# Third steps of rounds 6 to 8: mixing moved to right behind the scores, exponents moved to the head of ScalarE's step

## The chip, the cores and the metric

The kernel runs on the 8 cores of one Trainium2 chip. Each core takes one of the 8 sequences (512 tokens of 128 values) and computes one transformer layer for it; the cores exchange nothing. The metric is the device time of the slowest core, in microseconds (us), as the median of several runs. The kernel before takes 139.94 us (three runs, 139.62 to 140.47).

## The reference

Per sequence `x` (512 x 128):

```
h   = layernorm(x)
q   = rope(h @ Wq) / 8         # 16 heads of 64
k   = rope(h @ Wk);  v = h @ Wv            # one head of 64, shared by all query heads
sim = q k^T, masked causally;  attn = softmax(sim)
x   = x + concat_heads(attn @ v) @ Wo
t   = layernorm(x)
p   = softmax(t @ gate_w^T); the two best of 8 experts get weights that sum to 1
out_e = silu(t @ w_gate^T + 2 (t A1_e) B1_e) * (t @ w_up^T + 2 (t A3_e) B3_e)
x   = x + sum_e weight_e * (out_e @ w_down^T + 2 (out_e A2_e) B2_e)
```

The experts share `w_gate`, `w_up` and `w_down` and differ in rank-16 updates.

## The kernel before, in words

Each engine runs its own instruction stream, whose order is written out by hand; semaphores (`wait_ge`, `then_inc`) are the only ties between them. Nothing is planned at run time.

Attention is a loop over 32 steps, n = 0 to 31, in 8 rounds of 4 steps (`step_of`: r = n // 4, s = n % 4). A round takes four of the 16 heads for one half of the tokens: rounds r = 0 to 3 the first half, r = 4 to 7 the second. Step s takes 128 tokens (l = s // 2) and two heads (p = s % 2). The text counts rounds from 1, so rounds 6 to 8 are r = 5 to 7, and the third step is s = 2. In the second half a step sees 384 keys (s = 0, 1) or 512 (s = 2, 3).

What one step n passes through:

- **Scores** on TensorE (`score`, lines 1059 and 1061): two products for each of two heads into PSUM banks 0 and 1 or 2 and 3.
- **Maxima** on VectorE (`row_max`, line 536): for each head the masked maximum, and the negated scores written to `probs`. One step later `row_reciprocal` inverts the row sums.
- **Exponents** on ScalarE (`exponents`, line 864): for each head one activation with a row sum, in place on `probs`.
- **Turning** on TensorE (`turn_probs`, line 1073), two steps later: transposes of `probs` into PSUM. In the second half every step's turned blocks go to the same banks, 4 and 5, so the turning of step m waits for the copies of all steps before m (`probs_T_ready`), and for the exponents of step m.
- **Copy** on ScalarE (`copy_turned`, line 873), in the same step as the turning: PSUM to `probs_T`.
- **Mixing** on TensorE (`mix_values`, line 1089), in the third (p = 0) and fourth (p = 1) step of the following round: values times turned probabilities, 16 matmuls in the second half, in a 128 x 64 form, into PSUM bank 7. The third step's mixing waits for the copies of the round before up to its third step, and for the sum into `x` (`add_to_x`, line 557), which frees bank 7.

Work once per round stands around that: in the first step `project_queries` (line 1010) for the next round, in the second `project_heads` (line 1099) for the round two before, in the third `transpose_queries` (line 1041) for the next round. Those transposes feed `high_queries` on ScalarE (lines 848 and 849, two activations) and then `split_queries` on VectorE (lines 494 and 496), which subtracts the converted part. Neither is in the last round. VectorE's stream in the third step is `row_max`, `row_reciprocal`, `split_queries`; in round 6 the statistics of the first token half for the second layernorm follow (lines 411 to 423), and normalising them in the fourth step (lines 445 to 462). In the first step `scale_heads` (line 568) stands ahead of `row_max`. In round 8's third step TensorE also does the rank products of the experts (`rank_inputs`, lines 1130 to 1132, six matmuls).

In the third step of rounds 2 to 8 the order on TensorE is scores, transposes of queries (or rank products), turning of step n - 2, mixing; on ScalarE it is conversions of queries, copy of step n - 2, exponents of step n.

SP's queue carries, besides the loads and stores, the row inverses of each round through DRAM to all partitions (lines 270 to 279). GpSimd rotates queries and splits weights. After the loop TensorE finishes attention and runs the expert products.

The functions that the diff touches, and what calls them:

Of the kernel before, what the change touches and what calls it, by code (L numbers as in the profile page):

```python
# [38 lines left out]
COUPLES = PAIRS // 2  # L39
ROUNDS = HALVES * COUPLES  # L40
ROUND_STEPS = HT * 2
# [21 lines left out]
def step_of(n):  # L63

    r, s = divmod(n, ROUND_STEPS)
    l, p = divmod(s, 2)
    return r, s, l, p, HT * (r // COUPLES) + l


def seen_keys(i):  # L70
# [4 lines left out]
def half(a):  # L75

    return slice(a * HS, (a + 1) * HS)
# [6 lines left out]
def wait_reuse(engine, semaphore, count):  # L84

    if count > 0:
        engine.wait_ge(semaphore, count)


def layer(nc, x_dram, wkv_dram, wq_dram, wo_dram, gate_dram, down_drams, rope_dram, inv_dram, out_dram):  # L90
    with ExitStack() as ctx:
# [101 lines left out]
        def scores(n):  # L193

            r, s, l, p, i = step_of(n)
            if r < COUPLES:
                return psum[:, (n + 2) % 3, :].rearrange("p (h s) -> p h s", h=2)
            return psum[:, 2 * p:2 * p + 2, :]
# [613 lines left out]
        def _(act):  # L812
# [28 lines left out]
            def high_keys(a):  # L841
                act.wait_ge(k_turned, a + 1)
                nc.scalar.activation(k_hi[:, half(a)], kT_ps[a], ACT.Copy, scale=KEY_SCALE).then_inc(k_high, 1)

            def high_queries(r):
                q = q_split[r % 2]
                act.wait_ge(q_turned, r + 1)
                nc.scalar.activation(q[0:DH, 0, :], queries[0:DH, :], ACT.Copy).then_inc(q_high, 1)
                nc.scalar.activation(q[DH:P, 1, :], queries[DH:P, :], ACT.Copy).then_inc(q_high, 1)
# [7 lines left out]
            def exponents(n):  # L857

                r, s, l, p, i = step_of(n)
                wait_reuse(act, inv_ready, n - ROUND_STEPS + 1)  # L860
                for h in range(2):
                    act.wait_ge(max_ready, 2 * n + h + 1)
                    at = probs[s][:, h, 0:(i + 1) * P]
                    nc.scalar.activation(at, at, ACT.Exp, bias=neg_max[:, s, h:h + 1], scale=-1.0,  # L864
                                         accum_out=row_sum[:, s, h:h + 1]).then_inc(exp_done, 1)

            def copy_turned(m):

                r, s, l, p, i = step_of(m)
                if s == 0:  # L870
                    wait_reuse(act, heads_in_psum, r - 1)
                act.wait_ge(probs_turned, m + 1)
                nc.scalar.activation(  # L873
                    probs_T[r % 2][:, 2 * p:2 * p + 2, 0:i + 1, l * P:(l + 1) * P],
                    turned(m).rearrange("p h (j q) -> p h j q", q=P), ACT.Copy) \
                    .then_inc(probs_T_ready, 1)

            def copy_normalised(a):
                act.wait_ge(x2T_in_psum, a + 1)
                nc.scalar.activation(x2T[:, half(a)], x2T_ps[a], ACT.Copy).then_inc(x2T_ready, 1)  # L880
                nc.scalar.activation(x2_hi[:, half(a)], x2T_ps[a], ACT.Copy).then_inc(x2_high, 1)

            def copy_logits(a):
                act.wait_ge(scored, a + 1)
                nc.scalar.activation(logits[:, tiles(a), :].rearrange("p i e -> p (i e)"), logits_ps[a], ACT.Copy) \
                    .then_inc(logits_ready, 1)

            def high_ranks(a):

                wait_reuse(act, zm_ready, 4 * a)  # L890
                wait_reuse(act, zm_step_ready, 4 * a)
                for m in range(2):
                    act.wait_ge(z_in_psum, 2 * a + 2)
                    nc.scalar.activation(z_hi[m][:, :], z_ps[m], ACT.Copy).then_inc(z_high, 1)

            def copy_masks(a):
                act.wait_ge(mask_turned, a + 1)
                nc.scalar.activation(mask_T[:, a, 0:2, :].rearrange("p k s -> p (k s)"), mask_ps[a], ACT.Copy) \
                    .then_inc(mask_T_ready, 1)

            def share_ratio(a):
                act.wait_ge(gap_ready, a + 1)
                nc.scalar.activation(ratio[:, tiles(a)], gap[:, tiles(a)], ACT.Tanh, scale=0.5).then_inc(ratio_ready, 1)
# [40 lines left out]
            for n in range(STEPS):  # L944
                r, s, l, p, i = step_of(n)
                if n == 3:
                    high_keys(1)
                if n == 2 or (s == 2 and 1 <= r < ROUNDS - 1):
                    high_queries(r + 1)
                if s >= 2:  # L950
                    copy_turned(n - 2)
                exponents(n)
                if s < 2 and n >= 2:
                    copy_turned(n - 2)

                if r == COUPLES + 2 and s == 3:
                    copy_normalised(0)
                if r == COUPLES + 3 and s == 0:
                    copy_logits(0)
                if r == COUPLES + 3 and s == 2:  # L960
                    share_ratio(0)
                    high_ranks(0)
                if r == COUPLES + 3 and s == 3:
                    copy_masks(0)
# [34 lines left out]
        def _(pe):  # L999
# [77 lines left out]
            def mix_values(r, p):  # L1077

                a = r // COUPLES
                if p == 0:  # L1080

                    wait_reuse(pe, x_added, r)

                pe.wait_ge(probs_T_ready, ROUND_STEPS * r + ROUND_STEPS - 1 + p)
                last_chunk = HT * (a + 1) - 1
                for j in range(last_chunk + 1):
                    lo = max(0, j - HT * a) * P
                    for h in range(2):
                        last = nc.tensor.matmul(mixed[h * DH:(h + 1) * DH, p * HS + lo:(p + 1) * HS], v[:, j, :],  # L1089
                                                probs_T[r % 2][:, 2 * p + h, j, lo:HS], start=(j == 0),  # L1090
                                                stop=(j == last_chunk))
                if p == 1:
                    last.then_inc(heads_in_psum, 1)

            def project_heads(r):
                pe.wait_ge(heads_T_ready, r + 1)
                for l in range(HT):
                    for p in range(2):
                        last = nc.tensor.matmul(mixed[:, l * P:(l + 1) * P],  # L1099
                                                heads_T[:, (p * HT + l) * P:(p * HT + l + 1) * P],  # L1100
                                                wo[:, 2 * (r % COUPLES) + p, :], start=(p == 0), stop=(p == 1))
                last.then_inc(wo_done, 1)
# [151 lines left out]
            for n in range(STEPS):  # L1254
                r, s, l, p, i = step_of(n)
                if s == 0 and r >= 1:
                    pe.wait_ge(q_ready, r + 2)
                if n == 2:

                    pe.wait_ge(q_ready, 2)  # L1260

                    pe.wait_ge(late_q_copied, 1)
                score(n)
                if n == 1:
                    transpose_queries(1)
                if n == 3:
                    turn_keys(1)
                if r == 1 and s == 0:
                    pe.wait_ge(wq_loaded[2], 16)
                if s == 0 and 1 <= r < ROUNDS - 1:  # L1270
                    project_queries(r + 1)
                if s == 1 and r >= 2:
                    project_heads(r - 2)
                if s == 2 and 1 <= r < ROUNDS - 1:
                    transpose_queries(r + 1)
                if r == COUPLES + 3 and s == 2:
                    rank_inputs(0)
                if n >= 2:
                    turn_probs(n - 2)
                if n == ROUND_STEPS + 2:  # L1280
                    pe.wait_ge(wo_loaded, 16)

                    pe.wait_ge(late_k_copied, 1)
                    pe.wait_ge(v_ready, 2)
                if s == 2 and r >= 1:
                    mix_values(r - 1, 0)
                if s == 3 and r >= 1:
                    mix_values(r - 1, 1)

                if r == COUPLES + 2 and s == 3:  # L1290
                    turn_normalised(0)
                if r == COUPLES + 3 and s == 0:
                    score_experts(0)
                if r == COUPLES + 3 and s == 3:
                    turn_masks(0)
# [116 lines left out]
```

## Time and profile before

| | |
|---|---|
| median of three runs | 139.94 us (139.62 to 140.47) |
| profiled execution, its own time | 139.06 us |
| its span (slowest core, first to last instruction) | 137.2 us |
| spans of the 8 cores | 134.5 to 137.2 us |
| TensorE (PE) busy | 124.4 us, 91% |
| TensorE weight loads (PEld) busy | 105.5 us, 77% |
| VectorE (DVE) busy | 97.7 us, 71% |
| ScalarE (ACT) busy | 88.5 us, 64% |
| GpSimd (POOL) busy | 37.9 us, 28% |
| share of TensorE in the chain that ended last | 65% |

A profiled execution is recorded on the slowest core, here core 7. All positions are us from the start of its span. Matmuls are pipelined and their ends are modelled, so a busy TensorE is not one at its peak, and a short wait can lie inside a busy stretch. The chain that ended last is followed back from the last instruction, at each step to what released it or to the instruction before it on its engine. The granted clock of 1.00 means 2.4 GHz throughout a stretch.

### The profile page before, as it was taken

How to read it: one execution, taken by the hardware profiler on the slowest of the kernel's cores; microseconds unless marked ns; L12 is line 12 of the kernel's file. 1: busy time of each engine (PE TensorE's matmuls, PEld its weight loads, DVE VectorE, ACT ScalarE, POOL GpSimd, SP SyncE). 2: the span in 40 equal slices, each digit the busy share in tenths (PEclk: the TensorE clock that was granted, in tenths of full speed). 3: DMA queues.
4: the chain of work that ended last, by engine and by line, in shares of the span. 5: the costliest groups of instructions: out<-in, count | busy, mean ns of one | idle time of the engine just before them, and what ended most of it. 6: DMA issues, size and time to landing. Idle time of an engine off the chain costs nothing.

```text
span 137.2 us, 2799 instructions; the slowest of 8 cores (134.5 to 137.2 us)
## 1 busy us (share of the span) xinstructions
PE 124.4 (91%) x892; PEld 105.5 (77%) x892; DVE 97.7 (71%) x361; ACT 88.5 (64%) x241; POOL 37.9 (28%) x64
## 2 busy tenths in 40 slices
PE   5856779696998999999999999999999999999992
PEld 5635668575796877897798789779789998999881
DVE  0768879559696987969896668865337897369923
ACT  3214997867878889999778789689614771079010
POOL 5026901504118063062209900000542000640000
PEclk9999689999999999999999999999999999999999
DMA  3699300020201102002001100200110000000001
GB/s 108 189 306 296 105 2 5 23 56 1 76 5 45 32 4 76 5 1 76 2 1 41 43 0 1 79 5 1 40 37 5 0 0 0 0 0 5 19 22 41
DMA packets 9343, 6.02 MB, mean 44 GB/s; under 512 B 1264, under 2 KB 8432, under 8 KB 9328
## 3 DMA queue, kind: packets, MB, share of 16 engines
q1 hardware_dynamic: 8768, 5.45, 13.4%
q10 hardware_dynamic: 560, 0.39, 1.1%
q8 instruction: 7, 0.11, 0.4%
q14 instruction: 8, 0.07, 0.2%
HBM read 5.54 MB, written 0.29 MB: 43 GB/s over the span
## 4 chain that ended last, share of the span: by engine, by line
PE 65%; DVE 12%; DMA 10%; issue 4%; SPq 3%; POOL 3%; ACT 2%; DVEq 0%; ACTq 0%; POOLq 0%
PE psum L1089 12%; PE psum L1073 10%; PE psum L1130 7%; PE psum L1132 7%; PE psum L1131 7%; PE psum L1059 6%; DMA inv_wide<-inverses 5%; PE psum L1061 5%; PE psum L1099 3%; DVE probs L536 3%; PE psum L1041 2%; DMA x<-in_x 2%; DMA inverses<-inv_turned 2%; SPq L272 2%; ACT probs L864 2%
## 5 line engine op out<-in xcount | busy, mean ns | idle before, releaser
L864 ACT ACTIVATE probs<-probs,neg_max 128x128 f32<-128x128 f32 (+3 forms) x64 | 35.3, 555 | 7.3 <-DVE neg_max L536 7.2
L536 DVE CUSTOM_DVE_ANT_0 probs<-psum,mask 128x128 f32<-128x128 f32 (+3 forms) x64 | 28.7, 487 | 9.5 <-PE psum L1061 9.2
L1059 PE MATMUL psum<-k_hi,q_split 128*128 128x256 f32 (+2 forms) x64 | 23.6, 378 | 2.4 <-DVE q_split L487 1.4
L873 ACT ACTIVATE probs_T<-psum 128x256 f32<-128x256 f32 (+3 forms) x32 | 22.2, 694 | 4.3 <-PE psum L1073 4.0
L1073 PE MATMUL psum<-ident,probs 128*128 128x128 f32 x160 | 23.0, 275 | 0.4 <-ACT probs_T L873 0.3
L1089 PE MATMUL psum<-probs_T,v 128*64 128x256 f32 (+1 forms) x192 | 20.6, 352 | 0.0
L1061 PE MATMUL psum<-k_lo,q_split 128*128 128x256 f32 (+2 forms) x64 | 20.5, 331 | 0.0
L1073 PEld LDWEIGHTS psum<-ident,probs 128*128 128x128 f32 x160 | 18.7, 142 | 2.3 <-issue 1.1
L1089 PEld LDWEIGHTS psum<-probs_T,v 128*64 128x64 f32 x192 | 12.4, 136 | 7.1 <-issue 2.0
L1059 PEld LDWEIGHTS psum<-k_hi,q_split 128*128 128x128 f32 x64 | 12.6, 197 | 5.3 <-issue 3.7
L316 POOL TENSOR_TENSOR q_rot<-q_cos,q_sin 128x256 f32<-128x256 f32 x6 | 4.4, 727 | 36.2 <-DVE q_sin L477 36.2
L1061 PEld LDWEIGHTS psum<-k_lo,q_split 128*128 128x128 f32 x64 | 12.7, 198 | 0.4
L864 ACT ACTIVATION_READ_ACCUMULATOR probs<-probs,neg_max 128x1 f32 x64 | 12.2, 191 | 0.0
L381 POOL TENSOR_TENSOR zm_hi<-mask_T,z_hi 128x256 fp32r<-128x256 f32 x4 | 2.9, 732 | 30.9 <-DVE zm_lo L655 30.9
L910 ACT ACTIVATE gated<-psum 128x256 f32<-128x256 f32 x16 | 6.0, 384 | 7.0 <-PE psum L1132 6.7
L568 DVE TENSOR_TENSOR heads_T<-psum,inv_wide 128x512 f32<-128x512 f32 x8 | 5.5, 691 | 6.7 <-DMA inv_wide<-inverses 5.1
L663 DVE TENSOR_TENSOR hidden<-gated,psum 128x256 f32<-128x256 f32 x16 | 6.6, 418 | 3.1 <-ACT gated L910 3.1
L1041 PE MATMUL psum<-ident,q_rot 128*128 128x128 f32 x32 | 5.6, 301 | 3.5 <-POOL q_rot L317 3.3
L1010 PE MATMUL psum<-wq,xnT 128*128 128x256 f32 x32 | 8.3, 382 | 0.3 <-DMA wq<-in_wq 0.3
L1099 PE MATMUL psum<-wo,heads_T 128*128 128x128 f32 x64 | 8.5, 276 | 0.0
L1099 PEld LDWEIGHTS psum<-wo,heads_T 128*128 128x128 f32 x64 | 8.0, 191 | 0.1
L1041 PEld LDWEIGHTS psum<-ident,q_rot 128*128 128x128 f32 x32 | 3.8, 150 | 5.3 <-POOL q_rot L317 4.5
(167 smaller groups left out, 266.7 us busy)
## 6 DMA issues: line engine op xcount, KB each, us to landing
inv_wide<-inverses SPq DMA_DIRECT2D x16, 128.0 KB, 3.1
wo<-in_wo SPq DMA_DIRECT2D x1, 512.0 KB, 9.7
inverses<-inv_turned SPq DMA_DIRECT2D x32, 1.0 KB
wq<-in_wq SPq DMA_DIRECT2D x1, 256.0 KB, 5.8
w_gate<-in_w_gate SPq DMA_DIRECT2D x1, 256.0 KB, 8.1
w_up<-in_w_up SPq DMA_DIRECT2D x1, 256.0 KB, 8.3
b_gate<-in_b_gate SPq DMA_DIRECT2D x1, 256.0 KB, 8.5
b_up<-in_b_up SPq DMA_DIRECT2D x1, 256.0 KB, 8.2
```

The source lines that it names most:

```text
L536: nc.vector.tensor_tensor_reduce(out=probs[s][:, h, 0:(i + 1) * P], in0=scores(n)[:, h, 0:(i + 1) * P], in1=mask[:, S - (i + 1) * P:], sca ...
L864: nc.scalar.activation(at, at, ACT.Exp, bias=neg_max[:, s, h:h + 1], scale=-1.0, accum_out=row_sum[:, s, h:h + 1]).then_inc(exp_done, 1)
L873: nc.scalar.activation(probs_T[r % 2][:, 2 * p:2 * p + 2, 0:i + 1, l * P:(l + 1) * P], turned(m).rearrange("p h (j q) -> p h j q", q=P), A ...
L1041: last = nc.tensor.transpose(out, q_rot[:, 2 * s:2 * s + 2, :].rearrange("p h d -> p (h d)"), ident[:, :])
L1059: nc.tensor.matmul(out, q, k_hi[:, 0:seen_keys(i)], start=h == 0 or not together, stop=False, skip_group_check=True)
L1061: last = nc.tensor.matmul(out, q, k_lo[:, 0:seen_keys(i)], start=False, stop=h == 1 or not together, skip_group_check=True)
L1073: last = nc.tensor.transpose(turned(m)[:, h, j * P:(j + 1) * P], probs[s][:, h, j * P:(j + 1) * P], ident[:, :])
L1089: last = nc.tensor.matmul(mixed[h * DH:(h + 1) * DH, p * HS + lo:(p + 1) * HS], v[:, j, :], probs_T[r % 2][:, 2 * p + h, j, lo:HS], start= ...
L1099: last = nc.tensor.matmul(mixed[:, l * P:(l + 1) * P], heads_T[:, (p * HT + l) * P:(p * HT + l + 1) * P], wo[:, 2 * (r % COUPLES) + p, :], ...
L1130: nc.tensor.matmul(out, w_hi[n][:, at], hi, start=start, stop=False, **more)
L1131: nc.tensor.matmul(out, w_hi[n][:, at], lo, start=False, stop=False, **more)
L1132: return nc.tensor.matmul(out, w_lo[n][:, at], hi, start=False, stop=stop, **more)
```

## The change

In the third steps of rounds 6 to 8 TensorE calls `mix_values(r - 1, 0)` right behind the scores, ahead of the transposes of queries (rounds 6 and 7), of the rank products (round 8) and of the turning. In the same steps ScalarE calls `exponents(n)` ahead of the conversions of queries and of the copy of step n - 2. Calls, operands and semaphores are the same; only their place in the two streams differs.

```diff
@@ -65,6 +65,12 @@
...
+def mixed_first(n):
+
+    r, s = divmod(n, ROUND_STEPS)
+    return r > COUPLES and s == 2
...
@@ -945,11 +951,14 @@
                 if n == 3:
                     high_keys(1)
+                if mixed_first(n):
+                    exponents(n)
                 if n == 2 or (s == 2 and 1 <= r < ROUNDS - 1):
                     high_queries(r + 1)
                 if s >= 2:
                     copy_turned(n - 2)
-                exponents(n)
+                if not mixed_first(n):
+                    exponents(n)
                 if s < 2 and n >= 2:
                     copy_turned(n - 2)
...
@@ -1271,6 +1280,8 @@
                 if s == 1 and r >= 2:
                     project_heads(r - 2)
+                if mixed_first(n):
+                    mix_values(r - 1, 0)
                 if s == 2 and 1 <= r < ROUNDS - 1:
                     transpose_queries(r + 1)
...
@@ -1282,7 +1293,7 @@
...
-                if s == 2 and r >= 1:
+                if s == 2 and r >= 1 and not mixed_first(n):
                     mix_values(r - 1, 0)
                 if s == 3 and r >= 1:
                     mix_values(r - 1, 1)
```

## Rows read from the trace of the kernel before

**Rows 1.** Stretches: length, busy of PE, PEld, DVE, ACT, POOL; granted clock, DMA share, GB/s

```profile
13.70:17.10 3.40, 2.50 (x13) 2.24 (x14) 2.83 (x14) 3.33 (x15) 3.24 (x4) 0.70 0.33 111
52.70:100.30 47.60, 47.47 (x373) 38.49 (x369) 34.08 (x123) 38.61 (x85) 13.66 (x18) 1.00 0.09 27
68.16:73.08 4.92, 4.92 (x39) 4.77 (x37) 4.87 (x17) 3.67 (x10) 1.28 (x2) 1.00 0.01 1
100.30:134.50 34.20, 34.02 (x240) 31.40 (x238) 24.23 (x81) 14.05 (x42) 4.97 (x8) 1.00 0.02 5
```

**Rows 2.** Chain that ended last, round 7: start us, us, engine, tile, line, count

```profile
72.45 0.87 PE psum L1073 x8
...
74.25 0.44 PE psum L1041 x4
74.68 0.81 PE psum L1073 x6
75.50 1.67 PE psum L1089 x16
77.16 0.43 PE psum L1059
...
78.30 0.66 PE psum L1073 x6
...
80.62 0.37 PE psum L1113 x2
```

**Rows 3.** Timeline, weight loads, round 7's third step: start, duration, operation [idle before]

```profile
74.62 0.64 PEld L1073 LDWEIGHTS psum<-ident,probs 128*128 128x128 f32 x6 [0.17 <-issue]
...
75.43 1.49 PEld L1089 LDWEIGHTS psum<-probs_T,v 128*64 128x64 f32 x16 [0.17 <-issue]
```

**Rows 4.** Timeline, ScalarE, third and fourth step of round 7

```profile
73.50 1.01 ACT L873 ACTIVATE probs_T<-psum 128x1024 f32<-128x1024 f32 x1
...
74.72 0.59 ACT L848 ACTIVATE q_split<-psum 64x512 fp32r<-64x512 f32 x1 [0.21 <-PE psum L1041]
...
75.96 0.81 ACT L873 ACTIVATE probs_T<-psum 128x768 f32<-128x768 f32 x1
...
76.66 0.71 ACT L864 ACTIVATE probs<-probs,neg_max 128x512 f32<-128x512 f32 x1
...
77.98 0.19 ACT L864 ACTIVATION_READ_ACCUMULATOR probs<-probs,neg_max 128x1 f32 x1
...
78.99 0.81 ACT L873 ACTIVATE probs_T<-psum 128x768 f32<-128x768 f32 x1 [0.82 <-PE psum L1073]
```

**Rows 5.** Timeline, VectorE, second and third step of round 7

```profile
72.66 0.41 DVE L557 TENSOR_TENSOR x<-psum,x 128x256 f32<-128x256 f32 x1
...
74.29 0.69 DVE L536 CUSTOM_DVE_ANT_0 probs<-psum,mask 128x512 f32<-128x512 f32 x1 [1.22 <-PE psum L1061]
```

**Rows 6.** Timeline, ScalarE and weight loads, first two steps of round 7

```profile
69.83 0.62 ACT L864 ACTIVATE probs<-probs,neg_max 128x384 f32<-128x384 f32 x1 [1.01 <-DVE neg_max L536]
...
71.04 1.00 ACT L873 ACTIVATE probs_T<-psum 128x1024 f32<-128x1024 f32 x1
...
72.18 0.91 PEld L1073 LDWEIGHTS psum<-ident,probs 128*128 128x128 f32 x8
```

**Rows 7.** Timeline, VectorE, from round 6's third step to round 7's first

```profile
61.90 0.69 DVE L536 CUSTOM_DVE_ANT_0 probs<-psum,mask 128x512 f32<-128x512 f32 x1 [1.22 <-PE psum L1061]
...
63.32 0.68 DVE L494 TENSOR_TENSOR q_split<-psum,q_split 64x512 fp32r<-64x512 f32 x1
...
65.95 0.69 DVE L536 CUSTOM_DVE_ANT_0 probs<-psum,mask 128x512 f32<-128x512 f32 x1 [0.24 <-PE psum L1061]
...
69.17 0.56 DVE L536 CUSTOM_DVE_ANT_0 probs<-psum,mask 128x384 f32<-128x384 f32 x1
```

**Rows 8.** Chain that ended last, third and fourth step of round 8

```profile
86.74 0.12 PE psum L1130
...
90.90 0.66 PE psum L1073 x6
```

## Prediction, made before the changed kernel had run

> **What bounds the kernel now.** I read the busy time by stretch first. From 52.70 us, in round 5's third step, to 100.30 us, where the last mixing ends, TensorE is busy for 47.47 of 47.60 us at a granted clock of 1.00, and from there to 134.50 us for 34.02 of 34.20 [rows 1]. The reader should see that there is next to no idle TensorE time to win, and none behind the loop in which a loss could vanish: whatever makes TensorE stand still in rounds 6 to 8 moves the end of the kernel by as much.
>
> Next the chain of waits in the third and fourth step of round 7 (n = 26 and 27; round 6 looks the same). TensorE ends the scores of step 26 at 74.25, transposes queries until 74.69, turns step 24's probabilities in 0.81, mixes in 1.67, then scores and turns step 25 from 78.30 [rows 2]. Turning six blocks took 0.66 at 78.30, so 0.15 of the 0.81 is a wait; its weight loads begin at 74.62, and ScalarE's copy of step 23 ended at 73.50 + 1.01 = 74.51 [rows 2 to 4]. The load row calls the gap issue; I read it as the release by that copy, which came 0.11 earlier. If it is something else, the sum below stays, since ScalarE sets it. That wait, about 0.15 in rounds 6 and 7 each, is all that the new order can take off TensorE.
>
> Then ScalarE in the same steps: copy of step 23, two conversions of queries, copy of step 24 done at 75.96 + 0.81 = 76.77, and only then the exponents, which fall into TensorE's mixing and scoring. Before the copy at 78.99 it had been idle for 0.82 [rows 4]. So the copy of step 24, for which the turning of step 25 waits because all turned blocks share one PSUM buffer, is done 1.5 us ahead of need. The change spends exactly this lead.
>
> **The change, part by part, in rounds 6 and 7.** No instruction, transfer or semaphore is added, and no DMA is issued from the moved code; SP's and GpSimd's queues keep their order. The cost is in who waits.
>
> TensorE, round 7: mixing starts at 74.25. Its own waits are covered: the sum into x that it needs ended at 72.66 + 0.41 = 73.07 [rows 5], the copy of step 22 at 72.04 [rows 6]. It takes 1.67, of which 0.17 is a gap in the weight loads on entering the 128x64 form [rows 2, 3]. No row shows this form straight behind scores; the bounds are no gap and 0.17, and I take 0.17, since the load rows show it at the same change of form. That gives 75.92. Leaving the form costs 0.15 (0.37 for two transposes at 80.62, where four took 0.44), so the queries end at 75.92 + 0.15 + 0.44 = 76.51, step 24 is turned by 77.17, and the scores of step 27, at the 0.93 that those of step 26 took (from 72.45 + 0.87 = 73.32 to 74.25), end at 78.10, where they ended at 78.30 [rows 2]. TensorE is 0.20 ahead there.
>
> The Trainium skill, page "TensorEngine Tiling (Array Packing)", section "Tiling Modes", states that changing the tiling mode drains TensorE. By that rule the move saves no entry gap, which gives the 0.17 taken; were there no gap behind scores, the sum below would fall by only about 0.05 a round, since ScalarE then sets the pace. The trace agrees with a gap of 0.17 where the form changes behind transposes.
>
> ScalarE, round 7: VectorE's maxima start at 74.29 [rows 5]. In a 384-wide step exponents began 69.83 - 69.17 = 0.66 after the maxima did [rows 6, 7]; a 512-wide maximum is 0.69 instead of 0.56, so here 0.79, at 75.08. Two exponents and their sums occupy 76.66 to 78.17, less the 0.1 by which an instruction here overlaps the one before (76.66 against 76.77) [rows 4], so ScalarE is free at 76.49. The queries' conversions wait for the transposes (they started 74.72 - 74.69 = 0.03 behind them): 76.54. The pair lasts 75.96 - 74.72 = 1.24, so the copy of step 24 runs from 77.78 to 78.59. TensorE's weight loads followed the copy of step 23 by 0.11, so 78.70. A turning released that way ended at 75.50, which is 0.88 behind its first load, against 0.66 in the flow; it thus counts as started 0.22 behind the load, at 78.92 instead of 78.30 [rows 2 to 4]. TensorE loses **0.62 in round 7 and 0.62 in round 6**, the 0.15 won already subtracted. Both feeders of ScalarE (exponents done 76.49, queries transposed 76.51) arrive together, so one alone being wrong hardly helps. With releases of 0.03 to 0.14 and either entry gap I bound it at 0.5 to 0.75 a round.
>
> **What follows on VectorE between rounds 6 and 7.** VectorE's low part of the queries waits for ScalarE's conversion. Round 6 runs 12.39 us ahead of round 7 (maxima at 61.90 and 74.29), and there VectorE's low part started at 63.32 [rows 5, 7]; now the first conversion ends at 76.54 - 12.39 + 0.59 = 64.74, and 0.10 later VectorE starts, at 64.84, 1.52 late. Queued behind it are the statistics of x and the maxima of step 23, which had 0.24 idle ahead of them: they slip 1.28, from 65.95 to 67.23. From there VectorE has no slack (it is busy for 4.87 of 4.92 us from 68.16), and the maxima of step 24 slip from 69.17 to 70.45 [rows 1, 7], though their scores are only 0.62 late. ScalarE stood idle for 1.01 waiting for those maxima, and its copy of step 22 comes right behind their exponents: it moves from 71.04 to 72.32. TensorE's turning of step 23 waits for that copy; its loads began at 72.18, 0.14 behind its end, and move to 73.46, so it starts at 73.46 + 0.22 = 73.68 against 72.45 + 0.62 = 73.07 [rows 2, 6]. Another **0.61**. Round 7's third step has no statistics in it, and VectorE was idle for 1.22 before its maxima at 74.29 [rows 5], so there the lag ends. For this term the bounds are 0 (VectorE catches up) and 0.7.
>
> **Round 8** has no queries to convert. TensorE: 86.74 + 1.67 + 0.15, six products of 0.12 for the ranks in 0.70, turning of step 28 in 0.66: 89.92. ScalarE copies it 0.03 later for 0.81, to 90.76; loads at 90.87, started at 91.09 against 90.90 [rows 2, 4, 8]: **0.19**, bounds 0.1 and 0.35.
>
> **Sum:** 0.62 + 0.61 + 0.62 + 0.19 = 2.04 us. The profiled execution took 139.06 us (span 137.2 and 1.9 around it), which gives 141.1; the median of the runs, 139.94, lies 0.9 above it, and I set the forecast on the median: **142.0 us**. The bounds add up to 1.1 and 2.55, so 141.0 to 142.5.
>
> **The rivals.**
>
> *VectorE absorbs its lag.* Then 0.62 + 0.62 + 0.19 = 1.43, or 1.1 to 1.5: 141.4 us. For it: one sub-microsecond lag has several instructions in which to shrink. Against it: the 0.24 is the only idle time VectorE shows on that way [rows 7].
>
> *Not slower: the wait goes and nothing takes its place.* The mechanism is the wait of 0.15 for the copy of step 23, gone in rounds 6 and 7, and at best the 0.17 entry gap in three rounds: 0.30 to 0.81 less, 139.6 to 139.1 us. It decides at the release of step 25's turning: ScalarE's copy of step 24 would have to end by 78.10 - 0.22 - 0.11 = 77.77, which is where I have it starting. For it: ScalarE's 0.82 of idle time. Against it: exponents, conversions and copy stand in one queue and come to 3.5 us behind 75.08 by their own rows [rows 4].
>
> *The clock falls.* The pauses could bring TensorE's clock down. From 13.70 to 17.10 us it was busy for only 2.50 of 3.40 and the granted clock was 0.70, a mix of the levels 2.4 and 1.2 GHz [rows 1]. One such stretch costs 0.30 x 3.40 = 1.0 us: 143.0 us. Against it: in rounds 6 to 8 the forecast leaves TensorE idle for some 2 us out of the 38 from 74.25 - 12.39 = 61.86 to 100.30. The Trainium skill, page "TensorE: Matmul & The Clock Gate", Part 1, says that idleness halves the clock; by that rule this case becomes real only if the pauses bunch, and the trace shows that a fall does happen in a thinly filled stretch.
>
> That the change does not do what it says cannot be: each engine's order is written out.
>
> **How the numbers follow.** Forecast 0.62, VectorE absorbs 0.23, not slower 0.07, clock 0.08. The likeliest time is 142.0. The range 141.0 to 142.8 takes in the bounds of the sum, the second case, and a little of the clock's and of the runs' own spread (139.62 to 140.47). One per cent, about what a measurement here can tell from no change, is 1.40 us, so the line is at 141.34. Slower by more: nearly all of the forecast (0.59), under half of the second case (0.09), the clock (0.08): 0.76. Within: 0.03 + 0.14 + 0.05 = 0.22. Faster: 0.02.
>
> **What would show it.** In the profile after: mixing directly behind the scores in the third steps; ScalarE without idle time between those exponents and the copy two steps back; TensorE idle for about 0.8 before the turning in the fourth steps of rounds 6 and 7, released by that copy; maxima of round 6's fourth step some 1.3 us late, and TensorE idle for about 0.6 before the turning in round 7's second step; 0.2 in round 8. The prediction is wrong if the fourth steps' turning follows its scores without a pause, if round 7's second step shows none, or if the pauses are there and the end does not move by their sum.

## The result, and the profile after

The changed kernel takes **142.8 us** (median of four runs, 142.54 to 143.01) against 139.82 us for the kernel before in the same comparison (139.62 to 140.47). The ratio is 1.021 with a 95% interval of 1.0165 to 1.0255, that is 2.3 to 3.6 us slower. The forecast was 142.0 us, in a range of 141.0 to 142.8, and slower by over 1% with a chance of 0.76. Medians here and below are of all runs, while the ratios leave out disturbed runs, such as two at 153 us, with a granted clock of 0.82 to 0.83 on two cores of one die, of the kernel listed as "rounds 7 and 8 only" below.

The profiled execution took 142.54 us. The head of its page, and its row of granted clocks:

```profile
span 140.7 us, 2799 instructions; the slowest of 8 cores (138.0 to 140.7 us)
...
PE 125.4 (89%) x892; PEld 105.5 (75%) x892; DVE 97.7 (69%) x361; ACT 88.6 (63%) x241; POOL 37.9 (27%) x64
...
PEclk9999999999999999999999999999999999999999
```

The instructions are as many as before, and VectorE's and ScalarE's busy time did not move. The time is waiting. To find where, a mark is needed that every round has once; differences between marks do not depend on when a core started. The mark used here is VectorE's transposition of the round's row inverses, in the first step of the next round (the last behind the loop). These are the four marks of rounds 5 to 8 in the timelines of VectorE (start, duration, line, operation), before and then after; each is from the slowest core of its execution (core 7 and core 1), and line 552 of before is line 558 of after.

```profile
57.93 0.21 DVE L552 STREAM_TRANSPOSE inv_turned<-row_inv 128x32 f32<-128x32 f32 x1
...
70.32 0.21 DVE L552 STREAM_TRANSPOSE inv_turned<-row_inv 128x32 f32<-128x32 f32 x1
...
82.88 0.21 DVE L552 STREAM_TRANSPOSE inv_turned<-row_inv 128x32 f32<-128x32 f32 x1
...
94.27 0.21 DVE L552 STREAM_TRANSPOSE inv_turned<-row_inv 128x32 f32<-128x32 f32 x1
```

```profile
59.29 0.21 DVE L558 STREAM_TRANSPOSE inv_turned<-row_inv 128x32 f32<-128x32 f32 x1
...
72.89 0.21 DVE L558 STREAM_TRANSPOSE inv_turned<-row_inv 128x32 f32<-128x32 f32 x1
...
86.03 0.21 DVE L558 STREAM_TRANSPOSE inv_turned<-row_inv 128x32 f32<-128x32 f32 x1
...
97.72 0.21 DVE L558 STREAM_TRANSPOSE inv_turned<-row_inv 128x32 f32<-128x32 f32 x1
```

The three intervals, called round 6, 7 and 8 below, went from 12.39, 12.56 and 11.39 us to 13.60, 13.14 and 11.69. On each of the eight cores they lie within 0.03 us of the cores' median, 12.38, 12.55 and 11.39 before and 13.61, 13.11 and 11.70 after, so they resolve far more than the times do. Their sum grew by **2.10 us**. Behind the last mark the span has 42.93 us before and 42.98 after: nothing is given back. The other 1.36 us of this pair of traces (59.29 against 57.93) were lost before the first reordered step; the runs of unchanged text, below, say what is known of them.

**The wait in round 7.** The scores of step 26 end 2.52 us later than before (VectorE's maxima start at 76.81, where [rows 5] have 74.29). From there on ScalarE's timeline answers to [rows 4], and the weight loads to [rows 3]:

```profile
77.60 0.72 ACT L870 ACTIVATE probs<-probs,neg_max 128x512 f32<-128x512 f32 x1 [0.52 <-DVE neg_max L542]
...
79.05 0.59 ACT L854 ACTIVATE q_split<-psum 64x512 fp32r<-64x512 f32 x1
...
80.29 0.81 ACT L879 ACTIVATE probs_T<-psum 128x768 f32<-128x768 f32 x1
...
82.13 0.81 ACT L879 ACTIVATE probs_T<-psum 128x768 f32<-128x768 f32 x1 [1.03 <-PE psum L1082]
```

```profile
76.70 1.49 PEld L1098 LDWEIGHTS psum<-probs_T,v 128*64 128x64 f32 x16 [0.37 <-issue]
...
81.21 0.64 PEld L1082 LDWEIGHTS psum<-ident,probs 128*128 128x128 f32 x6 [1.05 <-issue]
```

Exponents, conversions and the copy of step 24 (80.29 to 81.10) follow each other without a pause, and the loads for turning step 25 start 0.11 behind the copy. Less the 2.52, that is 75.08, 76.53, 77.77 and 78.69, where the forecast had 75.08, 76.54, 77.78 and 78.70. In the chain of waits the third step's end now runs through ScalarE, which did not appear there before:

```profile
79.12 0.52 ACT q_split L854
...
80.29 0.82 ACT probs_T L879
81.11 0.14 issue
81.24 0.85 PE psum L1082 x6
82.09 1.66 PE psum L1098 x16
```

The following mixing starts at 82.09 - 2.52 = 79.57. In the chain of before it stands here:

```profile
78.95 1.67 PE psum L1089 x16
```

So 0.62 is lost.

**The lag on VectorE.** Its timeline from round 6's third step on, as in [rows 7], and the loads for turning step 23 in round 7's second step, as in [rows 6]:

```profile
66.13 0.68 DVE L500 TENSOR_TENSOR q_split<-psum,q_split 64x512 fp32r<-64x512 f32 x1 [1.49 <-ACT q_split L854]
...
67.55 0.48 DVE L417 BATCH_NORM_STATS2 stats<-x 128x6 f32<-128x128 f32 x2
...
68.56 0.69 DVE L542 CUSTOM_DVE_ANT_0 probs<-psum,mask 128x512 f32<-128x512 f32 x1
...
71.75 0.55 DVE L542 CUSTOM_DVE_ANT_0 probs<-psum,mask 128x384 f32<-128x384 f32 x1
```

```profile
74.73 0.86 PEld L1082 LDWEIGHTS psum<-ident,probs 128*128 128x128 f32 x8 [0.50 <-issue]
```

VectorE waits 1.49 for ScalarE's first conversion. Less 1.36, its low part starts at 64.77 (forecast 64.84), the next maxima at 67.20 (67.23), those of step 24 at 70.39 (70.45), and the loads for turning step 23 at 73.37 (73.46).

**Round 8.** The copy of step 28 ends at 93.20 + 0.81 = 94.01, and the turning that waits for it loads 0.11 later, in ScalarE's and the weight loads' timelines:

```profile
93.20 0.81 ACT L879 ACTIVATE probs_T<-psum 128x768 f32<-128x768 f32 x1 [0.97 <-PE psum L1082]
```

```profile
94.12 0.63 PEld L1082 LDWEIGHTS psum<-ident,probs 128*128 128x128 f32 x6 [0.53 <-issue]
```

### The profile page after: what moved, and what is told of

Same layout as the page of the kernel before. It is cut to its first block, busy times and chain, and to the rows that moved or that the text cites. A ratio compares the mean times of both kernels' runs of the same rounds, so it can differ in the third digit from the quotient of the medians.

```text
span 140.7 us, 2799 instructions; the slowest of 8 cores (138.0 to 140.7 us)
## 1 busy us (share of the span) xinstructions
PE 125.4 (89%) x892; PEld 105.5 (75%) x892; DVE 97.7 (69%) x361; ACT 88.6 (63%) x241; POOL 37.9 (27%) x64
## 4 chain that ended last, share of the span: by engine, by line
PE 55%; ACT 16%; DMA 11%; issue 6%; DVE 5%; SPq 5%; POOL 0%; ACTq 0%; POOLq 0%; DVEq 0%
ACT probs L870 9%; DMA inv_wide<-inverses 8%; PE psum L1139 7%; PE psum L1082 7%; PE psum L1140 7%; PE psum L1141 7%; PE psum L1098 7%; ACT probs_T L879 4%; SPq L278 3%; DVE probs L542 3%; DMA inverses<-inv_turned 3%; PE psum L1068 3%; PE psum L1249 3%; PE psum L1019 3%; PE psum L1070 2%
## 5 line engine op out<-in xcount | busy, mean ns | idle before, releaser
L1068 PE MATMUL psum<-k_hi,q_split 128*128 128x256 f32 (+2 forms) x64 | 22.7, 367 | 2.7 <-DVE q_split L493 1.4
L1070 PE MATMUL psum<-k_lo,q_split 128*128 128x256 f32 (+2 forms) x64 | 19.9, 322 | 0.0
L1068 PEld LDWEIGHTS psum<-k_hi,q_split 128*128 128x128 f32 x64 | 12.1, 188 | 5.0 <-issue 3.2
L1070 PEld LDWEIGHTS psum<-k_lo,q_split 128*128 128x128 f32 x64 | 12.1, 189 | 0.4
L500 DVE TENSOR_TENSOR q_split<-psum,q_split 64x512 fp32r<-64x512 f32 x7 | 4.8, 684 | 6.7 <-ACT q_split L854 6.7
L1019 PE MATMUL psum<-wq,xnT 128*128 128x256 f32 x32 | 9.3, 420 | 0.0
```

Of the source, the lines that this page charges most:

```text
L1019: last = nc.tensor.matmul(projected[r][:, l * 2 * P:(l + 1) * 2 * P], xnT[:, i * P:(i + 1) * P], wq[:, c * 2 * P:(c + 1) * 2 * P], start=T ...
L1068: nc.tensor.matmul(out, q, k_hi[:, 0:seen_keys(i)], start=h == 0 or not together, stop=False, skip_group_check=True)
L1070: last = nc.tensor.matmul(out, q, k_lo[:, 0:seen_keys(i)], start=False, stop=h == 1 or not together, skip_group_check=True)
```

## The experiments

Each kernel ran beside the kernel before on the same chip; over these comparisons the median of the kernel before was 139.41 to 140.0 us. The intervals are the median over the eight cores of the profiled execution; the ratio is to the kernel before in the same comparison.

| kernel | rounds 6, 7, 8, us | sum against before | median, us | ratio, 95% interval |
|---|---|---|---|---|
| before | 12.38, 12.55, 11.39 | | 139.82 | |
| after | 13.61, 13.11, 11.70 | +2.10 | 142.8 | 1.021 (1.0165 to 1.0255) |
| ScalarE's move alone | 13.56, 13.07, 11.40 | +1.71 | 141.44 | 1.014 (1.0085 to 1.0193) |
| TensorE's move alone | 13.61, 13.11, 12.37 | +2.77 | 143.23 | 1.025 (1.0183 to 1.032) |
| after, statistics first | 13.01, 13.18, 11.70 | +1.57 | 141.44 | 1.015 (1.0079 to 1.0217) |
| text of after, no step selected | 12.38, 12.55, 11.39 | 0 | 140.11 | 1.004 (1.0008 to 1.0075) |
| the same again | 12.38, 12.55, 11.40 | +0.01 | 139.12, one run | |
| before again | 12.38, 12.55, 11.39 | 0 | 139.83, one run | |
| queries first | 12.75, 12.91, 11.70 | +1.04 | 140.75 | 1.008 (1.0038 to 1.0115) |
| rounds 7 and 8 only | 12.38, 13.18, 11.70 | +0.94 | 140.45 | 1.007 (1.0032 to 1.0113) |
| after again | 13.61, 13.10, 11.70 | +2.09 | 142.81 | 1.018 (1.0106 to 1.0246) |
| before, statistics first | 12.38, 12.55, 11.39 | 0 | 139.68 | 0.998 (0.9959 to 1.0008) |
| fourth step too, rounds 7 and 8 | 12.38, 12.37, 11.01 | -0.56, then +1.2 behind | 140.37, one run | |
| the same, round 7 alone | 12.38, 12.37, 11.48 | -0.09 | 139.98 | 1.003 (0.999 to 1.0066) |

**ScalarE's move alone.**

```diff
-                if mixed_first(n):
-                    mix_values(r - 1, 0)
...
-                if s == 2 and r >= 1 and not mixed_first(n):
+                if s == 2 and r >= 1:
                     mix_values(r - 1, 0)
```

> ScalarE's move alone (exponents first in the third steps of rounds 6 to 8), TensorE in the old order. Queue theory (the forecast's): the copy of step n - 2 still stands behind exponents and conversions, so the turning in the fourth step begins at 78.87 instead of 78.30 in round 7: 0.57 in rounds 6 and 7 each, VectorE's lag 0.6 between them, nothing in round 8 (step 28 is turned early there): 1.7 us from round 6's to round 8's first step and behind. Rival, the form change (TensorE pays for mixing right behind scores, not ScalarE's order): no loss in rounds 6 to 8. On the remainder: the changed kernel lost 0.9 us between rounds 3 and 4, ahead of any changed step, where SP's four issues of the inverses took 2.1 to 3.0 us instead of 1.3 to 1.7; if that goes with the streams' new order it shows here too, and the whole is +2.6 us, otherwise +1.7 us.

The marks in VectorE's timeline:

```profile
58.65 0.21 DVE L558 STREAM_TRANSPOSE inv_turned<-row_inv 128x32 f32<-128x32 f32 x1
...
72.21 0.21 DVE L558 STREAM_TRANSPOSE inv_turned<-row_inv 128x32 f32<-128x32 f32 x1
...
85.28 0.21 DVE L558 STREAM_TRANSPOSE inv_turned<-row_inv 128x32 f32<-128x32 f32 x1
...
96.68 0.21 DVE L558 STREAM_TRANSPOSE inv_turned<-row_inv 128x32 f32<-128x32 f32 x1
```

The three intervals are 1.18, 0.52 and 0.01 us longer than before: the 1.7 of the queue theory. TensorE runs in the old order here, so a change of its matmul form cannot be the cause of this loss. The remainder between rounds 3 and 4 did not show: round 4's interval is 8.53, as before.

**TensorE's move alone.**

```diff
-                if mixed_first(n):
-                    exponents(n)
...
-                if not mixed_first(n):
-                    exponents(n)
+                exponents(n)
```

> TensorE's move alone (mixing right behind the scores in the third steps of rounds 6 to 8), ScalarE in the old order. Queue theory: the conversions now wait for transposes that end at 76.51 instead of 74.69, the copy of step n - 2 ends at 78.59 all the same, so 0.62 in rounds 6 and 7 each, VectorE's lag 0.6, 0.2 in round 8; on top the exponents, now behind the copy, end 1.2 us late in round 8, and the last inverses with them, which may cost up to 0.9 behind the loop: +2.0 to +3.0 us. Rival, ScalarE's new order is what costs: about 0. The remainder of 0.9 between rounds 3 and 4, if it shows, comes on top.

```profile
58.61 0.21 DVE L558 STREAM_TRANSPOSE inv_turned<-row_inv 128x32 f32<-128x32 f32 x1
...
72.22 0.21 DVE L558 STREAM_TRANSPOSE inv_turned<-row_inv 128x32 f32<-128x32 f32 x1
...
85.33 0.21 DVE L558 STREAM_TRANSPOSE inv_turned<-row_inv 128x32 f32<-128x32 f32 x1
...
97.69 0.21 DVE L558 STREAM_TRANSPOSE inv_turned<-row_inv 128x32 f32<-128x32 f32 x1
```

Rounds 6 and 7 lose exactly what the whole change loses, and round 8 loses 0.98. The two halves are therefore not two prices to be added: ScalarE's copy waits for whichever of its two predecessors comes last, exponents or transposed queries, and either half alone sends it to the same place, to within 0.05 us in the intervals. Given TensorE's half, ScalarE's half costs nothing in rounds 6 and 7 and saves 0.67 in round 8. Not all of that is kept: behind the last mark this kernel needs 42.76 us in the median of the cores where before needs 42.95, so 0.19 of its loss comes back there.

**The statistics ahead of the queries' low part.**

```diff
+                if r == COUPLES + 1 and s == 2:
+                    row_stats(1, tiles(0))
+                    variances(1, tiles(0))
+                    guard_variances(1, tiles(0))
                 if s == 2 and 1 <= r < ROUNDS - 1:
                     split_queries(r + 1)
...
-                if r == COUPLES + 1 and s == 2:
-                    row_stats(1, tiles(0))
-                    variances(1, tiles(0))
-                    guard_variances(1, tiles(0))
```

> The changed kernel with VectorE's statistics of the second layernorm ahead of the low part of the queries in round 6's third step, so that they run while VectorE waits for ScalarE's conversion. Queue theory with VectorE's lag: the pause of 0.6 before the turning in round 7's second step goes, about -0.6 us against the changed kernel (142.8), so 142.2. Rival, the lag is not VectorE's queue: no difference, 142.8.

```profile
58.99 0.21 DVE L558 STREAM_TRANSPOSE inv_turned<-row_inv 128x32 f32<-128x32 f32 x1
...
72.00 0.21 DVE L558 STREAM_TRANSPOSE inv_turned<-row_inv 128x32 f32<-128x32 f32 x1
...
85.20 0.21 DVE L558 STREAM_TRANSPOSE inv_turned<-row_inv 128x32 f32<-128x32 f32 x1
...
96.89 0.21 DVE L558 STREAM_TRANSPOSE inv_turned<-row_inv 128x32 f32<-128x32 f32 x1
```

Round 6 gets 0.60 back and round 7 loses 0.07 more, which leaves 0.53 in all. The loads for turning step 23, which stood idle for 0.50 in after, follow the loads ahead of them without a pause:

```profile
73.86 0.91 PEld L1082 LDWEIGHTS psum<-ident,probs 128*128 128x128 f32 x8
```

So the lag was VectorE's queue behind the conversion. A counterpart puts the same diff on the kernel before:

> The kernel before with VectorE's statistics ahead of the low part of the queries in round 6's third step, as in the changed kernel with the statistics first. Queue theory: ScalarE's conversions are early here and VectorE does not wait for them, so the statistics only change places: 12.4, 12.55 and 11.39 us between the inverses behind round 5 as before, 0.0 us in all; what they won in the changed kernel was the lag, not the place. Rival, the place is better in itself: 0.5 us less.

All three intervals are those of before, and the ratio's interval holds 1. Where VectorE does not wait for the conversion, the new place of the statistics is worth nothing.

**Only rounds 7 and 8**, `return r > COUPLES + 1 and s == 2`.

> The change in rounds 7 and 8 only. Queue theory with VectorE's lag bound to round 6, the only round with the statistics: 0.56 in round 7 and 0.31 in round 8 as the changed kernel showed them, nothing in round 6: +0.9 us against the kernel before. Rival, the 1.23 of round 6 is the price of the first reordered step, wherever it is: +1.23 in round 7 and 0.31 in round 8, +1.5 us.

```profile
57.77 0.21 DVE L558 STREAM_TRANSPOSE inv_turned<-row_inv 128x32 f32<-128x32 f32 x1
...
70.16 0.21 DVE L558 STREAM_TRANSPOSE inv_turned<-row_inv 128x32 f32<-128x32 f32 x1
...
83.34 0.21 DVE L558 STREAM_TRANSPOSE inv_turned<-row_inv 128x32 f32<-128x32 f32 x1
...
95.05 0.21 DVE L558 STREAM_TRANSPOSE inv_turned<-row_inv 128x32 f32<-128x32 f32 x1
```

Round 7 loses 0.63 and not 1.23, so the other 0.60 of round 6's loss belongs to the statistics, and is no price of the first reordered step.

**Queries first.** TensorE transposes queries, then mixes, then turns; ScalarE converts, takes exponents, then copies.

```diff
@@ scalar stream, third step @@
-                if mixed_first(n):
-                    exponents(n)
                 if n == 2 or (s == 2 and 1 <= r < ROUNDS - 1):
                     high_queries(r + 1)
+                if mixed_first(n):
+                    exponents(n)
                 if s >= 2:
                     copy_turned(n - 2)
@@ tensor stream, third step @@
-                if mixed_first(n):
-                    mix_values(r - 1, 0)
                 if s == 2 and 1 <= r < ROUNDS - 1:
                     transpose_queries(r + 1)
+                if mixed_first(n):
+                    mix_values(r - 1, 0)
```

> Third steps of rounds 6 to 8 with TensorE in the order scores, transposes of queries, mixing, then turning, and ScalarE in the order conversions, exponents, copy. Queue theory: conversions end at 75.96 as before, exponents at 77.37, the copy of step n - 2 follows the turning (ends at 77.17) until 78.18, so the fourth step's turning starts at 78.51 instead of 78.30: 0.2 in rounds 6 and 7 each; VectorE's conversions are not late, so no lag between the rounds; round 8 has the changed kernel's order but for the place of nothing, 0.3 as measured there. Together +0.7 us between round 6's and the last round's inverses. Rival, mixing ahead of the turning costs in itself, wherever ScalarE stands: +0.56 or more in rounds 6 and 7 each, +1.4 us and more.

The weight loads and ScalarE in round 7 (its maxima start at 74.73, 0.44 behind [rows 5]):

```profile
77.94 0.81 ACT L879 ACTIVATE probs_T<-psum 128x768 f32<-128x768 f32 x1
...
78.87 0.64 PEld L1082 LDWEIGHTS psum<-ident,probs 128*128 128x128 f32 x6 [0.79 <-issue]
```

The intervals are 0.37, 0.36 and 0.31 us longer than before, 1.04 in all, with no lag between rounds 6 and 7. The queue theory had this right in kind: the loss in rounds 6 and 7 is less than 0.56 each, and the loads start 0.12 behind the copy's end. Its size was wrong, with 0.2 expected a round: the exponents took 1.55 (76.39 to 77.94) and not 1.41, so the copy began at 77.50 instead of 77.37 and, with the loads at 78.43 and the 0.22 of a released turning, the step starts 0.35 late.

**The text alone, twice, and both kernels again.** The 1.36 us ahead of the first reordered step ask for an explanation of their own. SP's queue in round 3, after and then in two runs of the text of after with no step selected (`return False`, so that every stream is that of before):

```profile
39.84 2.75 SPq L278 DMA_DIRECT2D inverses<-inv_turned  x4
```

```profile
39.94 2.76 SPq L278 DMA_DIRECT2D inverses<-inv_turned  x4
```

```profile
39.55 1.66 SPq L278 DMA_DIRECT2D inverses<-inv_turned  x4
```

> The text of the changed kernel with no step selected, so every engine's stream is that of the kernel before. If the 0.9 us between rounds 3 and 4 comes with the new text alone (where things lie in memory), SP's four issues in round 3 take 2.1 to 3.0 us and the whole is +0.9 us, 140.7. If it comes with the streams' new order: 1.3 to 1.7 us, and 139.8.

> The text of the changed kernel with no step selected, once more. If SP's long issue in round 3 (2.2 to 3.0 us for four) belongs to this text, it is there again on all cores; if it comes and goes from one loading of the program to the next, it may be gone (1.3 to 1.7 us).

The four issues took 1.1 us longer in the first of the two runs of one and the same text, and 1.66 in the second. Round 4's interval is then 8.9 to 9.8 us on the eight cores instead of 8.4 to 8.9. It waits for these inverses: in after the chain that ended last runs from SP's issues at 39.84 through the inverses' transfers, which end at 47.30, to `scale_heads` and the maxima ahead of round 4's mark. So the long issue belongs neither to the new order nor to the new text; it came with single executions, on all eight cores at once, in 2 of 14 profiled ones. What holds SP up there stays open. Both kernels again:

> The kernel before, once more. If SP's short issue in round 3 (1.3 to 1.7 us for four) belongs to its text, it is there again; if it changes from one loading to the next, it may show the 2.1 to 3.0 us of the changed kernel, and then some 0.9 us more between rounds 3 and 4.

> The changed kernel once more. If the 2.1 us that it lost behind round 5 are the change and the 0.9 us between rounds 3 and 4 came with that loading of the program, the intervals between the inverses behind round 5 are again 13.61, 13.11 and 11.70 us, SP's four issues in round 3 may take 1.3 to 1.7 us, and the whole is then +2.1 us (141.5 to 142). If the 0.9 us belong to the change, SP's issues take 2.1 to 3.0 us again and the whole is +3.0 us.

Before again shows the short issue, and after again does too, with the same 13.61, 13.10 and 11.70 behind round 5. That profiled execution took 141.84 us; the comparison as a whole gives 1.018 (1.0106 to 1.0246), or 1.5 to 3.4 us, which holds the 2.1 us of the intervals. The first null comparison came out at 1.004 with an interval that leaves 1 out, on streams that are equal: that much the comparison of times can err.

**Mixing first in the fourth step as well, rounds 7 and 8.** If the turning in the fourth step waits for the copy, 1.67 us of mixing can be put ahead of it.

```diff
-    return r > COUPLES and s == 2
+    return r > COUPLES + 1 and s >= 2
...
                 if mixed_first(n):
-                    mix_values(r - 1, 0)
+                    mix_values(r - 1, s - 2)
...
-                if s == 3 and r >= 1:
+                if s == 3 and r >= 1 and not mixed_first(n):
                     mix_values(r - 1, 1)
```

> Rounds 7 and 8 alone, with mixing right behind the scores and exponents first in the fourth step as well as in the third, so that 1.67 us of mixing lie between the copy of step n - 2 and the turning that waits for it. Queue theory: no pause before that turning in round 7; but ScalarE then copies behind the exponents once more, so the turning one step later waits, 0.25 us over the kernel before in round 7 (against 0.63 for the change there), and in round 8 the last copies are late, up to 0.7 us. Rival, the move costs by itself: 0.63 in round 7 as for the change.

The marks, and TensorE's turning of step 30 behind the loop in its timeline:

```profile
58.60 0.21 DVE L558 STREAM_TRANSPOSE inv_turned<-row_inv 128x32 f32<-128x32 f32 x1
...
70.98 0.21 DVE L558 STREAM_TRANSPOSE inv_turned<-row_inv 128x32 f32<-128x32 f32 x1
...
83.35 0.21 DVE L558 STREAM_TRANSPOSE inv_turned<-row_inv 128x32 f32<-128x32 f32 x1
...
94.36 0.21 DVE L558 STREAM_TRANSPOSE inv_turned<-row_inv 128x32 f32<-128x32 f32 x1
```

```profile
94.91 1.07 PE L1082 MATMUL psum<-ident,probs 128*128 128x128 f32 x8 [0.55 <-ACT probs_T L879]
```

Round 7 is 0.18 faster than before, where 0.25 slower had been expected: the pause is gone, and so is the price of the move. Round 8's last inverses come 0.38 earlier, as its exponents are ahead of the copy; the copy of step 29 is late for it, TensorE waits 0.55 for it behind the loop, and the stretch behind the last mark grows from 42.93 to 44.14 us. The net is 0.6 us slower.

With round 7 alone so changed (`return r == COUPLES + 2 and s >= 2`):

> Round 7 alone, with mixing right behind the scores and exponents first in its third and fourth steps; rounds 6 and 8 in the old order. In the run with rounds 7 and 8 so changed, round 7 took 12.37 instead of 12.55 us between the inverses and gave back part of it in the next turnings; by round 8's third scores TensorE was 0.1 us ahead of the kernel before, and all that was lost (1.2 us behind the last inverses) came from round 8's fourth step. Queue theory: -0.1 us in all, below what the times can show, 12.37 + 11.45 us in the two intervals against 12.55 + 11.39. Rival, the loss behind the last inverses came from round 7: +0.6 us again.

12.37 + 11.48 against 12.55 + 11.39: 0.09 us less, and 42.95 us behind the last mark, so the loss of the kernel above was round 8's. The times can't show so little (1.003, 0.999 to 1.0066). No order tried here beats the kernel before by anything that a time could tell.

## Why the prediction was right, and where it was not

**The bound.** TensorE had next to no idle time to win and none behind the loop in which a loss could vanish. Both hold: 2.10 us were lost in the loop and 0.05 more behind it, and the best order tried won 0.09 in the end.

**The mechanism in the fourth steps.** As put: ScalarE's queue, not TensorE's, sets when step n - 2 is copied. Forecast 0.62 in rounds 6 and 7 each, measured 0.62 in round 7 and, by the mixing's loads at 68.47 - 1.36 = 67.11 against 66.50, 0.61 in round 6. These are the loads in round 6's fourth step, before and then after:

```profile
66.50 1.49 PEld L1089 LDWEIGHTS psum<-probs_T,v 128*64 128x64 f32 x16 [0.17 <-issue]
```

```profile
68.47 1.49 PEld L1098 LDWEIGHTS psum<-probs_T,v 128*64 128x64 f32 x16 [0.17 <-issue]
```

Either half of the change alone reproduces the loss.

**The drain.** The mixing was taken to cost the same behind scores as behind transposes, its entry gap included. In the chain it takes 1.67 there (89.88 to 91.55 in round 8), as it took behind transposes in [rows 2]. Its loads stand idle for 0.37 (the load row at 76.70 above) and not 0.17, but the chain does not grow by that. The Trainium skill, page "TensorEngine Tiling (Array Packing)", section "Tiling Modes", states that a change of tiling mode drains TensorE; the trace agrees with a gap in the loads on either side of the mixing, 0.37 ahead of it and 0.17 behind it.

**VectorE's lag.** Forecast 0.61 for TensorE's pause in round 7's second step; measured 0.54, from TensorE's shift of 75.83 - 73.32 - 1.36 = 1.15 at step 26's scores less the 0.61. The loads were released 0.09 earlier than forecast, mainly since VectorE followed ScalarE's conversion after 0.03 (66.10 to 66.13) and not the 0.10 allowed for.

**Round 8 was mis-sized.** Forecast 0.19, measured 0.31. The copy began 0.10 behind the turning's end (93.10 to 93.20) where 0.03 had been taken from [rows 4], and leaving the mixing's form cost 0.32 - 0.12 = 0.20 where 0.15 had been taken from [rows 2].

**The sum, and the median.** The terms came to 2.04 and the intervals to 2.10. The median moved by 2.98. The step that missed is the last one, which set this sum on the median of the runs shown, as if all that lies ahead of round 6 stayed as it was. In the profiled execution of after it did not: SP's issues in round 3 took 1.1 us longer, round 4's interval was 9.48 instead of 8.41, and no term had that. It is not the change's, since a run of equal streams had it and a further run of after had not. For the profiled execution the account closes to 0.03: 142.54 - 139.06 = 3.48, against 2.10 behind the first reordered step, 0.05 behind the last mark and 1.36 ahead, of which round 4 has 1.07.

For the median it is argued, not shown, as the other runs of after (143.0, 143.01 and 142.6) left no trace. Their core spans, averaged over the eight cores, are 139.2 to 139.3 us, nearer to the 139.5 of the profiled execution with the long issue than to the 138.6 of the later one without it. But a later run of after without a trace (143.4 us) averages 139.45 as well, and in the twelve profiled executions with the short issue the slowest core's mark of round 5 lies anywhere from 57.77 to 58.99. So how much of 2.98 - 2.10 = 0.9 us is SP's issue and how much the scatter of executions stays open. The median of 142.8 lies on the upper edge of the range, inside it only by the room left there for the clock and the spread of runs; that part of the agreement is luck.

**The rivals.** That VectorE absorbs its lag fell with the statistics-first run and its counterpart; by the prediction's own bounds this case reached up to 0.75 + 0.75 + 0.35 = 1.85 us, not 1.5, which changes no conclusion. The wait that goes with nothing in its place was real but small: 0.18 us in round 7 and 0.09 us in the end, in the last two kernels, where the pause was removed. The clock rival's 143.0 us happens to lie nearest to the median, but the clock did not fall: from 30 to 134 us the granted clock is 1.00 on all eight cores, before and after. The Trainium skill, page "TensorE: Matmul & The Clock Gate", Part 1, says that idleness lowers it; the pauses here, such as 0.64 us of idle TensorE in round 7's fourth step, did not bring it down.

## What to carry to other kernels

An engine that looks idle in front of a step may be holding a lead that another engine lives on: before a queue is reordered, take the last item that the change moves back, find the instruction that waits for it, and compare the item's new end with the time at which that instruction needs it. Two halves of a reordering that feed the same instruction are not prices to add; the later one sets it. Where times scatter by half a per cent, a mark that each round passes once on every core, here VectorE's transposition of the inverses, shows hundredths of a microsecond.

## What the runs showed that was not expected

- Two of 14 profiled executions had SP's four DMA issues of round 3 at 2.1 to 3.0 us instead of 1.28 (cores 0, 2, 4, 6) and 1.66 (cores 1, 3, 5, 7), on all eight cores at once, and round 4's interval longer by 0.8 to 0.9 us in the mean; the same streams ran with and without.
- A turning that is released by a copy loads its weights 0.10 to 0.12 us behind the copy's end in the kernels here where that wait ended last, and counts as started about 0.22 later still (loads at 81.21 and end at 82.09 in round 7 after, where the six blocks take 0.66 in the flow). Such a step is charged some 0.33 us, not 0.11.
